# Gradient sweep over pairs of tiles, written out, with the queries moved into the block sweep

**Profiler page.** One profiled execution on the slowest core, in us unless ns is written; L12 is line 12 of the kernel. 1 busy time (PEld: TensorE's weight loads), 2 busy tenths in 40 slices (PEclk: granted clock), 3 DMA queues, 4 the chain that ended last, 5 costly groups with the idle time before them and its releaser, 6 DMA issues.

```text
span 2875.7 us, 49135 instructions
## 1 busy us (share of the span) xinstructions
PE 2626.7 (91%) x15720; PEld 2275.3 (79%) x15720; DVE 1958.9 (68%) x4423; ACT 1591.8 (55%) x3141; POOL 699.3 (24%) x1082
## 2 busy tenths in 40 slices
PE   4888787787889569999999999999999999999998
PEld 3666666676667459898989889888989898989887
DVE  5988797787998766566666656665656565666654
ACT  2433343333444346666666666666666666666665
POOL 6545454544553231101101011010101111011000
PEclk8999999999999779999999999999999999999999
DMA  3111111111110221110001010101011110101000
GB/s 110 58 65 49 56 61 47 65 45 52 61 44 30 87 82 37 33 36 23 30 26 47 26 48 26 48 26 47 27 41 33 37 36 29 34 17 43 23 23 15
DMA packets 79575, 123.65 MB, mean 43 GB/s; under 512 B 3963, under 2 KB 72362, under 8 KB 77354
## 3 DMA queue, kind: packets, MB, share of 16 engines
q1 hardware_dynamic: 79354, 120.87, 12.9%
HBM read 59.42 MB, written 36.86 MB: 33 GB/s over the span
## 4 chain that ended last, share of the span: by engine, by line
PE 63%; POOL 1%; issue 1%; DVE 0%; DMA 0%; SPq 0%; ACT 0%; ACTq 0%; DVEq 0%; POOLq 0%
PE p L1459 55%; PE p_z L1459 5%; PE p_t L1465 2%; PE p_z L1515 1%; POOL ffn_w L1220 0%; DMA qin<-q_dram 0%; PE p_z L1529 0%; POOL rstd L1203 0%; POOL feat L1214 0%; POOL var_eps L1198 0%; SPq L1169 0%; PE p L1465 0%; DVE rs L1418 0%; DVE ffn_w L1442 0%; PE p_z L1525 0%
## 5 line engine op out<-in xcount | busy, mean ns | idle before, releaser
L1459 PE MATMUL p<-ffn_w,h2s 128*125 128x256 f32 x4608 | 603.2, 283 | 2.2 <-DVE h2s L1332 2.2
L1459 PEld LDWEIGHTS p<-ffn_w,h2s 128*125 128x125 f32 x4608 | 576.4, 186 | 19.4 <-DVE h2s L1332 3.0
L1459 PE MATMUL p<-h1s,ffn_w 128*128 128x500 f32 x2304 | 563.5, 393 | 1.0 <-DVE h1s L1332 1.0
L1459 PE MATMUL p<-xt_use,ffn_w 128*128 128x500 f32 x2304 | 561.2, 392 | 0.0
L1332 DVE TENSOR_TENSOR h2s<-h2f,h2s 128x500 fp32r<-128x500 f32 x384 | 262.5, 684 | 437.4 <-ACT h2s L1240 436.2
L1459 PEld LDWEIGHTS p<-xt_use,ffn_w 128*128 128x128 f32 x2304 | 426.6, 189 | 80.4
L1459 PEld LDWEIGHTS p<-h1s,ffn_w 128*128 128x128 f32 x2304 | 419.5, 188 | 76.4 <-DVE h1s L1332 1.2
L1235 ACT ACTIVATE h2f<-p,bn_shift,bn_scale 128x500 f32<-128x500 f32 x384 | 295.3, 769 | 319.0 <-PE p L1459 319.0
L1332 DVE TENSOR_TENSOR h1s<-h1f,h1s 128x500 fp32r<-128x500 f32 x384 | 261.0, 680 | 216.4 <-ACT h1s L1240 214.2
L1325 DVE SCALAR_TENSOR_TENSOR acc<-p,gate,acc 125x256 f32<-125x256 f32 x768 | 329.8, 475 | 37.2 <-PE p L1459 32.8
L1235 ACT ACTIVATE h1f<-p,bn_shift,bn_scale 128x500 f32<-128x500 f32 x384 | 295.3, 769 | 46.6 <-PE p L1459 46.6
(11 more groups left out here) (209 smaller groups left out, 3983.8 us busy)
## 6 DMA issues: line engine op xcount, KB each, us to landing
xt_use<-xt_new SPq DMA_DIRECT2D x24, 1000.0 KB, 10.4
h_dram<-hbuf SPq DMA_DIRECT2D x24, 500.0 KB
q_dram<-qbuf SPq DMA_DIRECT2D x96, 125.0 KB
qin<-q_dram SPq DMA_DIRECT2D x96, 125.0 KB
res<-h_dram SPq DMA_DIRECT2D x96, 125.0 KB
out_dram<-acc SPq DMA_DIRECT2D x24, 500.0 KB
rows<-in_x_dram SPq DMA_DIRECT2D x8, 1250.0 KB
rows<-in_x_dram SPq DMA_DIRECT2D x8, 1000.0 KB
```

The lines of the kernel that those rows point to most:

```text
L1459: last = mm(dst, left(h, k), right(g, k), start=start and n == 1, stop=stop and n == 3 * KT, skip_group_check=True)
```

**Old kernel.**

| what | value |
|---|---|
| measured time | 2880.26 us, median of 3 (2878.0 to 2880.73) |
| the profiled execution | 2877.51 us, span 2875.7 us |
| busy over the span | PE 91%, VectorE (DVE) 68%, ScalarE (ACT) 55%, GpSimd (POOL) 24% |
| gradient sweep, 150 to 700 us | PE 442.78, DVE 443.31, ACT 202.14, POOL 267.56 us busy; granted PE clock 0.95 |
| 960 to 980 us | PE 0.00 us busy, DVE 13.23 us: the weight update |
| block sweep, 1000 to 2870 us | PE 1843.02, DVE 1155.99, ACT 1220.01, POOL 216.95 us busy; granted PE clock 0.99 |
| transposes of the gradient sweep's normed tiles | the first starts at 34.5 us |
| weight gradients of layer 0 | the last matmul starts at 952.1 us |
| share of the chain that ended last | PE 63%; of that `p` L1459 55%, `p_z` L1459 5%, `p_t` L1465 (transposes) 2% |
| VectorE on 500 columns (`h1s`, `h2s`, L1332) | 680 and 684 ns each |

**Reference program.**

```python
h = blur3(maxpool2(x))                       # (8, 1500, 256), stride 2
n = layernorm(h)
# a memory layer that is trained for one step on the whole input, and then read
keys, queries, values = n @ Wk, n @ Wq, n @ Wv
rate = sigmoid(n @ Wlr + blr) * 0.1
def lmm(Ws, bs, x):                          # two layers
    for i in range(2): x = x + silu(x @ Ws[i] + bs[i])
    return x
gWs, gbs = grad(sum(mean((lmm(Ws, bs, keys) - values)**2) * rate))
nWs, nbs = adamw_step(Ws, gWs), adamw_step(bs, gbs)
h = h + lmm(nWs, nbs, queries)
# eight experts of three layers, mixed by a gate from the mean over the batch
n = layernorm(h)
w = softmax(mean(n, axis=0) @ Wr + br)
y = relu(bn2(relu(bn1(n @ W1[e])) @ W2[e])) @ Wo[e] + bo[e]     # e = 0..7
out = h + sum_e w[:, e] * y[:, e]
```

**Modification.** The gradient sweep's step now handles two tiles, so there are 48 steps (and 3 ahead, 1 behind), and they are all written out, with no loop. Stages have lags -3 (pool and blur), -2 (statistics), -1 (norm, transposes), 0 (forward) and 1 (backward); each stage has a PSUM bank of its own for a pair. The 512-wide product for keys and first layer is split into two 256-wide ones. The gates of the backward pass are built from Silu of the negated input and Tanh on ScalarE, partly in place in PSUM. The running sums of the bias gradients go from VectorE to GpSimd. The query product is gone from this sweep; in its place the split, transposed, normed input is stored (256 KB for each tile) and loaded again by the block sweep. There the query and the first retrieval layer come from one product that is 512 wide, whose weights are the queries' weights and their product with the updated first layer, which PE computes once between the sweeps. The transposes and splits of the queries are gone. Core of the diff:

```diff
-POOL, STATS, AGGR, RSTD, NORM, X_T, LAYER0, LAYER1, BACK1, GRAD0 = -1, 1, 2, 2, 3, 4, 5, 6, 7, 8
...
-        w_kz = sb("w_kz", [128, 2, KT, 2 * D], F32R)
+        wq_t = sb("wq_t", [128, KT, D])
+        w_k = sb("w_k", [128, 2, KT, D], F32R)
+        w_z = sb("w_z", [128, 2, KT, D], F32R)
         w_v = sb("w_v", [128, 2, KT, D + 2], F32R)
-        w_q = sb("w_q", [128, 2, KT, D], F32R)
...
         def gradient_steps(engine, step):
-            for t in range(NJ):
-                step(Step(0, t))
-            with engine.Fori(1, B - 1) as b:
-                for t in range(NJ):
-                    step(Step(b, t))
-            for t in range(NJ):
-                step(Step(B - 1, t))
-            for t in range(GRAD0):
-                step(Step(B, t))
+            for i in range(AHEAD, PAIRS * B):
+                step(Step(max(i // PAIRS, 0), i if i < 0 else i % PAIRS))
+            step(Step(B, 0))
...
+                    if s.has(CUR):
+                        one = s.batch(CUR)
+                        j = s.at(CUR)
+                        sp.wait_ge(xt_ready, s.n(CUR))
+                        sp.dma_start(xt_dram[one, 2 * j:2 * j + 2].rearrange("o a p n -> p (o a) n"),
+                                     x_t[:, s.slot(CUR, 2)].rearrange("p a h k t -> p a (h k t)").bitcast(F32)
+                                     ).then_inc(x_stored[s.slot(CUR, 2)], 16)
...
+                    if s.has(BACK):
+                        po.wait_ge(dz1_ready, s.n(BACK))
+                        if s.has(BACK + 1):
+                            po.wait_ge(summed1, s.n(BACK + 1))
+                        po.tensor_tensor(dz_sum[:, 1], dz_sum[:, 1], dz1[:, :, :], ALU.add).then_inc(summed1, 1)
...
+                    if s.has(BACK):
+                        po.wait_ge(dz0_ready, s.n(BACK))
+                        if s.has(BACK + 1):
+                            po.wait_ge(summed0, s.n(BACK + 1))
+                        po.tensor_tensor(dz_sum[:, 0], dz_sum[:, 0], dz0[:, :, :], ALU.add).then_inc(summed0, 1)
...
+                    if s.has(CUR):
+                        k = s.slot(CUR, 2)
+                        act.wait_ge(z0_filled, s.n(CUR))
+                        if s.has(CUR + 1):
+                            act.wait_ge(x1_ready, s.n(CUR + 1))
+                        nc.scalar.activation(s0[:, :, :], pair(p_z0), ACT.Silu).then_inc(s0_ready, 1)
+                        if s.has(CUR + 2):
+                            act.wait_ge(dz0_ready, s.n(CUR + 2))
+                        nc.scalar.activation(n0[:, k], pair(p_z0), ACT.Silu, scale=-1.0)
+                        nc.scalar.activation(t0[:, k], pair(p_z0), ACT.Tanh, scale=0.5).then_inc(gates0_ready, 1)
+                    if s.has(BACK):
+                        act.wait_ge(dz1t_filled, s.n(BACK))
+                        if s.has(BACK + 1):
+                            act.wait_ge(dx_filled, s.n(BACK + 1))
+                        nc.scalar.copy(dz1_t[:, :, HI], turned(p_z1)).then_inc(dz1th_ready, 1)
+                    if s.has(BACK):
+                        k = s.slot(BACK, 2)
+                        act.wait_ge(diff_ready, s.n(BACK))
+                        if s.has(BACK + 1):
+                            act.wait_ge(back_ready, s.n(BACK + 1))
+                        nc.scalar.activation(rdiff[:, 0, :], diff[:, 0, :], ACT.Identity, scale=rate[:, k, 0, :])
+                        nc.scalar.activation(rdiff[:, 1, :], diff[:, 1, :], ACT.Identity,
+                                             scale=rate[:, k, 1, :]).then_inc(rdiff_ready, 1)
...
+                        nc.scalar.activation(rate_t[:, :, :], p_v[0:TOK, :, D:D + 1], ACT.Tanh,
+                                             bias=half_bias[:, :], scale=0.5).then_inc(tanh_ready, 1)
+                        act.wait_ge(tanh_ready, s.n(CUR))
+                        nc.scalar.add(rate[:, k], rate_t[:, :, :], 1.0).then_inc(rate_ready, 1)
+                        act.wait_ge(x1t_filled, s.n(CUR))
+                        if s.has(CUR + 1):
+                            act.wait_ge(z1_filled, s.n(CUR + 1))
+                        nc.scalar.copy(x1_t[:, :, HI], turned(p_z0)).then_inc(x1th_ready, 1)
...
+                        act.wait_ge(z1_filled, s.n(CUR))
+                        if s.has(CUR + 1):
+                            act.wait_ge(dz0_ready, s.n(CUR + 1))
+                        nc.scalar.activation(pair(p_dx), pair(p_z1), ACT.Silu).then_inc(s1_ready, 1)
+                    if s.has(NORM):
+                        act.wait_ge(xt_filled, s.n(NORM))
+                        if s.has(NORM + 2):
+                            act.wait_ge(v_filled, s.n(NORM + 2))
+                            act.wait_ge(x_stored[s.slot(NORM + 2, 2)], s.stores(NORM + 2))
+                        nc.scalar.copy(x_t[:, s.slot(NORM, 2), :, HI], turned(p_k)).then_inc(xth_ready, 1)
+                    if s.has(CUR):
+                        k = s.slot(CUR, 2)
+                        nc.scalar.activation(p_v[0:TOK, :, 0:D], pair(p_z1), ACT.Silu, scale=-1.0).then_inc(n1_ready, 1)
+                        nc.scalar.activation(pair(p_z1), pair(p_z1), ACT.Tanh, scale=0.5).then_inc(t1_ready, 1)
+                        act.wait_ge(rate_ready, s.n(CUR))
+                        act.wait_ge(t1_ready, s.n(CUR))
+                        for a in range(2):
+                            m = p_z1[0:TOK, a * D:(a + 1) * D]
+                            last = nc.scalar.activation(m, m, ACT.Identity, scale=rate[:, k, a, :], bias=rate[:, k, a, :])
+                        last.then_inc(m1_ready, 1)
                 gradient_steps(act, step)
                 def scaled(n, bank):
                     grad = adam_parts[n][0]
-                    nc.scalar.activation(grad, bank, ACT.Copy, scale=GRAD_SCALE).then_inc(grad_scaled, 1)
...
+                            dve.wait_ge(g1_added, s.n(CUR + 2))
+                        nc.vector.tensor_tensor(x1[:, s.slot(CUR, 2)], pair(p_k), s0[:, :, :],
+                                                ALU.add).then_inc(x1_ready, 1)
...
+                        dve.wait_ge(v_filled, s.n(CUR))
+                        dve.wait_ge(x1_ready, s.n(CUR))
+                        nc.vector.tensor_tensor(u[:, :, :], x1[:, s.slot(CUR, 2)], p_v[0:TOK, :, 0:D],
                                                 ALU.subtract).then_inc(u_ready, 1)
...
-                    for lag, l, dz, ready, summed in ((BACK1, 1, dz1, dz1_ready, summed1),
-                                                      (GRAD0, 0, dz0, dz0_ready, summed0)):
-                        if s.has(lag):
-                            dve.wait_ge(ready, s.n(lag))
-                            if s.has(lag + 1):
-                                dve.wait_ge(summed, s.n(lag + 1))
-                            nc.vector.tensor_tensor(dz_sum[:, l, :], dz_sum[:, l, :], dz[:, s.slot(lag, 2), :],
-                                                    ALU.add).then_inc(summed, 1)
...
+                        dve.wait_ge(dx_filled, s.n(BACK))
+                        dve.wait_ge(rdiff_ready, s.n(BACK))
+                        nc.vector.tensor_tensor(pair(p_dx), rdiff[:, :, :], pair(p_dx), ALU.add).then_inc(back_ready, 1)
...
+                        dve.wait_ge(x1th_ready, s.n(CUR))
+                        low_turned(x1_t, p_z0).then_inc(x1t_ready, 1)
...
+                        dve.wait_ge(back_ready, s.n(BACK))
+                        dve.wait_ge(gates0_ready, s.n(BACK))
+                        nc.vector.scalar_tensor_tensor(out=pair(p_dx), in0=n0[:, k], scalar=-1.0, in1=pair(p_dx),
+                                                       op0=ALU.add, op1=ALU.mult).then_inc(e0_ready, 1)
+                        dve.wait_ge(e0_ready, s.n(BACK))
+                        if s.has(BACK + 1):
+                            dve.wait_ge(g0_added, s.n(BACK + 1))
+                            dve.wait_ge(summed0, s.n(BACK + 1))
+                        nc.vector.scalar_tensor_tensor(out=dz0[:, :, :], in0=t0[:, k], scalar=1.0, in1=pair(p_dx),
+                                                       op0=ALU.add, op1=ALU.mult).then_inc(dz0_ready, 1)
...
+                        dve.wait_ge(s1_ready, s.n(CUR))
+                        if s.has(CUR + 1):
+                            dve.wait_ge(rdiff_ready, s.n(CUR + 1))
+                        nc.vector.tensor_tensor(diff[:, :, :], u[:, :, :], pair(p_dx), ALU.add).then_inc(diff_ready, 1)
+                    if s.has(NORM):
+                        dve.wait_ge(xth_ready, s.n(NORM))
+                        low_turned(x_t[:, s.slot(NORM, 2)], p_k).then_inc(xt_ready, 1)
+                    if s.has(CUR):
+                        dve.wait_ge(n1_ready, s.n(CUR))
+                        dve.wait_ge(diff_ready, s.n(CUR))
+                        nc.vector.scalar_tensor_tensor(out=e1[:, :, :], in0=p_v[0:TOK, :, 0:D], scalar=-1.0,
+                                                       in1=diff[:, :, :], op0=ALU.add,
```

(193 more changed lines are left out.)

587 lines of the change are left out of this document (233 added, 354 removed).

**Outcome.** The edit saved 8.1% of the run time.

The kernel after the change takes 2648.06 us (median of 4 runs, 2646.57 to 2649.43) against 2880.16 us for the kernel before on the same chip: a ratio of 0.9195, 95% interval 0.9179 to 0.9211, so 232 us less. The prediction was 2718 us, with a range of 2670 to 2780: the direction is right, the size is outside the range.

A forecast was written before the change was run, and what follows sets the result against it. It took TensorE (PE) as nearest its limit in the gradient sweep, plus loop-boundary stalls of about 10 us a batch. 2880 - 197 (gradient sweep) + 4 (extra weight product) + 33 (block sweep) gave about 2715 to 2720; predicted 2718 us, range 2670 to 2780.

The forecast's parts named there:

- That PE would set the pace of the new step: New gradient sweep: PE binds at 14.0 us a pair, against VectorE about 10, ScalarE about 10 and GpSimd 12.
- at 8 of 10 us: VectorE's load in the old gradient sweep; giving its sums to GpSimd and pairing tiles leaves about 10 us a pair.
- 0.8 us a tile on PE's path: Gradient sweep: dropping the query products saves this much for each tile, since they hold PE for 0.81 us.
- about 7 us a tile, 14.0 a pair, with 0.5 for the tight chain: New gradient sweep: PE's time, plus 0.5 from the second layer's activation to the next pair's input; 14.5 us a pair.
- 755 was forecast: End of the last gradient product: 48 pairs at 14.5 are 696 us, start 10 later, drain 14; 755 instead of 952.
- VectorE's relief: Gradient sweep: running sums go to GpSimd, two tiles handled at once; about 10 us a pair by 0.68 us for 500 elements.
- About seven boundaries of 10 us, 70 us: Old gradient sweep's loop: each batch boundary costs about 10 us; written-out steps remove about seven, saving 70 us.
- 33 us forecast: Block sweep, net addition: 62 us for the wider product, less 19 for transposes and 10 for waits around them.
- forecast 62: Block sweep: first retrieval layer becomes 512 wide, six matmuls at 1.62 against 0.98 us, over 96 tiles 62 us more.
- forecast 19: Block sweep: two transposes a tile go, 0.10 us each by the chain's share, saving 19 us.
- The 10 us of waits around them: Block sweep: some waits around the removed transposes go too, saving 10 us.
- 4 us longer for its extra product: Ahead of the block sweep: the extra weight product costs 4 us.

**Why the prediction was wrong in size and right in direction.**

**The main cause.** The change made the kernel 232 us faster because a step of the gradient sweep went from 8.90 us for one tile to 12.74 us for two, 6.37 a tile. That is 243 us over 96 tiles; five stalls at the turns of the old loop, 53 us in all, are gone with it. Together they are 8 us more than the 288 us by which the sweep became shorter, and the block sweep gave back 50. The old step was held by VectorE (DVE), busy 90.6% of the time between two stalls, and not by TensorE (PE), although PE was the busiest engine over the whole span at 91%. Two runs of the old kernel show it: with five of the six matmuls of the query product left out, a tile still took 8.90 us and the kernel 2869.0 us, 10 us less; with only the running sums moved from VectorE to GpSimd it took 2805.7 us, 74 us less. In the new step VectorE is busy for 9.3 of the 12.74 us of two tiles, and PE sets the pace: with 576 more matmuls of 256 columns the new kernel took 2714.0 us, 66 us or 0.114 us each more, nearly what each holds PE (0.118 us).

**That PE would set the pace of the new step** was right, and for the reason given, a lighter VectorE. But the prediction also took PE for the engine that bounds the old sweep, with VectorE "at 8 of 10 us". That share (443.31 of 550 us) counts the loop's stalls in; between them VectorE was busy 90.6%. The price put on the query product, 0.8 us a tile on PE's path, is a little high as PE's work: where nothing waits the product holds PE for 0.71 to 0.72 us, 69 us in all. And it became a gain only once VectorE no longer held the step, which is why leaving most of it out of the old kernel gave 10 us.

**The step that failed: "about 7 us a tile, 14.0 a pair, with 0.5 for the tight chain".** It measured 12.74 us. The 0.5 us was a guess that nothing in the new trace bears out. The 7 us are about the old tile, 8.90 us, less the query product and less the 0.99 us of idle time that the timeline shows; that counts as work what was hidden waiting. In the old kernel:

```profile
302.43 0.88 PE L825 MATMUL p_v<-w_v,x_t 128*125 128x258 f32 x6
...
306.19 0.43 PE L832 MATMUL p_tz<-eye,dz 125*128 125x125 f32 x2 [0.16 <-DVE dz L709]
306.85 0.44 PE L832 MATMUL p_t<-eye,x 125*128 125x125 f32 x2 [0.23 <-DVE x L721]
```

Six matmuls of 258 columns show 0.88 us, but where no wait follows, as in the old kernel with the running sums moved to GpSimd, the next product starts 0.73 us behind them (292.00 to 292.73). One matmul of 256 columns shows 0.28 us while its neighbours start 0.12 apart. So each wait costs the idle time shown and another 0.15 to 0.17 us, the tail of a matmul that its successor would have overlapped, and a wait shorter than that is not shown at all. The Trainium skill, "TensorE: Matmul & The Clock Gate", section "Step-by-step: what each phase is for", says that one matmul's drain is covered by the next one's fill only when they follow on each other; these rows agree, with 0.88 us shown and 0.73 between starts. By an estimate from the new step and the query product, PE's real work for a tile of the old step was 6.37 + 0.72 = 7.1 us; 1.8 us was waiting, of which the brackets showed 0.60 + 0.16 + 0.23 = 0.99. The missed 1.76 us a pair (14.5 less 12.74), 47 times, is 83 us: the sweep's last gradient came at 673 us where 755 was forecast.

**VectorE's relief was argued from a part of its causes.** The prediction named the sums and the wider operations, and put VectorE at 10 us a pair, where 9.3 were measured. As large was where the operands lie. The same operation on the same shape took 902 ns at one place of the old step and 409 at another:

```profile
L700 DVE SCALAR_TENSOR_TENSOR f<-th,g x96: 414/957/964, 53.8 to 946.1; 125x256 f32<-125x256 f32 x96
```

```profile
L734 DVE SCALAR_TENSOR_TENSOR f<-th,g x96: 405/408/969, 48.1 to 940.6; 125x256 f32<-125x256 f32 x96
```

The three numbers are the shortest, the median and the longest, in ns, in the old kernel. Line 700 runs beside GpSimd's blur, line 734 when GpSimd is done with it:

```profile
413.57 0.92 POOL L478 TENSOR_TENSOR hbuf<-hbuf,tap 125x256 f32<-125x256 f32 x1
413.81 0.96 DVE L700 SCALAR_TENSOR_TENSOR f<-th,g 125x256 f32<-125x256 f32 x1
414.57 0.80 POOL L480 TENSOR_TENSOR hbuf<-hbuf,tap 125x256 f32<-125x256 f32 x1
414.81 0.84 DVE L709 SCALAR_TENSOR_TENSOR dz<-diff,rate,f 125x256 f32<-125x256 f32 x1
...
416.36 0.41 DVE L734 SCALAR_TENSOR_TENSOR f<-th,g 125x256 f32<-125x256 f32 x1
```

Both slow ones end 0.28 us behind the end of the GpSimd operation that they meet (414.49 and 415.37). After a stall of the loop GpSimd had finished its blur at 457.55 us, and the same two lines were fast:

```profile
459.26 0.41 DVE L700 SCALAR_TENSOR_TENSOR f<-th,g 125x256 f32<-125x256 f32 x1
459.71 0.48 DVE L709 SCALAR_TENSOR_TENSOR dz<-diff,rate,f 125x256 f32<-125x256 f32 x1
```

The reverse was measured too: with the sums moved to GpSimd in the old kernel, GpSimd worked beside the operation of line 734 as well, and it went from 409 to 861 ns. The Trainium skill, "SBUF — State Buffer", section "Who interferes with whom", says that a VectorE instruction with two SBUF inputs contends with a GpSimd instruction that reads SBUF, and one with at most one SBUF input, outside the modes that use two ports, does not; the trace agrees, with 0.96 us beside GpSimd and 0.41 without. In the new step the operations around the gates read one operand from PSUM and take 0.68 to 0.69 us for 512 columns, with GpSimd busier than before. The gate, `diff` and `dz` of the old second layer took 0.90 + 0.59 + 0.80 = 2.29 us a tile, and the two running sums 1.37 us. Without GpSimd, after the stall, they took 0.41 + 0.41 + 0.48 and 0.83 us, so contention was about 1.5 us a tile by estimate, and the sums themselves 0.83. `diff`, `e` and `dz` of the new layer are 2.06 us a pair. How much of the 232 us each of width, PSUM operands and sums is worth in the new kernel was not tried one by one, except for the sums: put back on VectorE there, they cost 13 us (2661.4 us).

**The loop.** "About seven boundaries of 10 us, 70 us" was said of the old kernel: there are five of 10.6 us, and with the old steps written out the sweep ended 53 us earlier, though the kernel took only 22 us less (2857.8 us), since the block sweep became slower. But written-out steps are no part of why the new sweep is short. With the loop put back into the new kernel its sweep ended at the same time (672.8 and 673.2 us), and the kernel took 2636.6 us: writing out costs this kernel 11 us. It does so in the block sweep, where PE waits for issue nine times, 9.7 us in all, once a turn of that sweep's own loop, and not at all with the loop put back.

**The block sweep: 33 us forecast, 50.5 measured.** The wider product is 0.65 to 0.68 us more a tile (1.37 to 1.40 against 0.72), 64 us; forecast 62. The transposes held PE for 0.14 to 0.19 us and the product behind them for some 0.08 more, together about 23 us (an estimate from two places in the timeline of the old block sweep); forecast 19. The 10 us of waits around them, taken off the sum, were not on PE's path. The issue gaps, about 1.1 us in each of ten turns, add 11 and were not foreseen: 64 - 23 + 11 = 52.

**The update between the sweeps** was put at 4 us longer for its extra product; it is 2.5 us shorter. The later start was put at 10 us and is 9.0.

**What to carry to other kernels.**

The engine with the largest busy share need not be the one that sets the pace: take work off it, and if the step keeps its length, look at the work of the engine it waits for. When you forecast a step without waits, count its work from the distances between starts where nothing waits, since every wait on PE also hid 0.15 to 0.17 us in its busy time here. Where GpSimd is busy beside VectorE, see what VectorE's operations take when one operand lies in PSUM, and time a loop against written-out steps in the whole program, since the price can fall on another part.

**What the runs showed of the hardware that was not expected.**

- A loop of 12 one-tile steps cost 10.6 us at each of its five jumps back (53 us in all); at one of them VectorE showed 6.83 us and then 4.21 us in which it waited for nothing but issue, and PE waited 9.77 us for VectorE. A loop of 6 two-tile steps over the same tiles showed none of it. The traces don't say why; a body with fewer VectorE instructions (some 100 against 228 in a turn) is one difference, and it wasn't varied alone. PE's body is as long in both, 552 and 553 matmuls.
- PE came out of such a stall at a granted clock of 0.50, 1.2 GHz (457 to 463 us), where it had 1.00, 2.4 GHz, before it: behind 9.77 us of idle time six matmuls of 258 columns took 1.45 us from start to start, in place of 0.73.
- How the first sweep is written changed the second, which was not edited: one turn of the block sweep took 153.24 us in the old kernel and 156.52 with the first sweep written out; 157.93 in the new kernel and 156.85 with its loop put back. With one product more in each of the new written-out steps PE waited for issue four times, 4.8 us in all, in place of nine times and 9.7 us, and a turn took 157.36 us. In these gaps PE waited for no other engine; what in the supply of instructions makes them (place, size, the jump) stays open.
- GpSimd is held up as well. Its sum of 512 columns took 1276 ns in one place and 2244 in another, where it runs beside VectorE's pooling, which reads two SBUF operands. No run parted the two:

```profile
308.59 1.22 DVE L635 TENSOR_TENSOR pool<-rows 125x1024 f32<-125x1024 f32 x1
...
308.75 2.20 POOL L448 TENSOR_TENSOR dz_sum<-dz_sum,dz 125x512 f32<-125x512 f32 x1 [1.99 <-DVE dz L734]
```
